# Middle rows' sums ahead of a slice's additions, row-phase taps in one run, centre taps one chunk sooner, column reads in front of column writes, two inverse row transforms in front of the even parts

## The chip, the core and the metric

The kernel runs on one core of one Trainium2 chip. The metric is the device time of one execution in microseconds (us); the shown time is the median of three runs. The engines are PE (TensorE, matrix products), DVE (VectorE), ACT (ScalarE), POOL (GpSimd) and SP (the queue that issues all transfers). Each works through its own list of instructions in order and waits on semaphores for the others.

## What is computed

For each of 16 images of 512 x 64 x 64 (float32): a 1x1 convolution to 256 channels, a 3x3 depthwise convolution, batch norm and relu; a 2-D Fourier transform; channel attention in 8 heads on the normalised spectra; a gate; two inverse transforms; a 1x1 convolution back to 512 channels and the residual. Cut from the reference:

```python
xr = jnp.einsum('bchw,oc->bohw', x, reduce_w) + reduce_b[:, None, None]
xr = lax.conv_general_dilated(xr, dw_w, (1, 1), 'SAME', feature_group_count=MID, ...)
...
xr = jax.nn.relu(xr)
fft_feat = jnp.fft.fft2(xr, norm='ortho')
...
attn = jax.nn.softmax((einsum(qn, qn) * temperature).real, axis=-1)
out = jnp.fft.ifft2(einsum(attn, qkv.real), norm='ortho').real
gated = g[:, :, None, None] * xr
fwm = jnp.fft.ifft2(fft_feat * jnp.fft.fft2(gated)).real
y = jnp.einsum('bchw,oc->bohw', concatenate([out, fwm], axis=1), post_w) + post_b[:, None, None] + x
```

## The kernel before

The images go one after the other ("batch" in the code). One ordered list of units, made by `unit_order`, is walked by PE, ACT and DVE, each doing its part of a unit in that order; SP has a loop of its own. A unit's product stands in one of three PSUM slots (`PSLOTS`) that are used in turn, so unit n can't start on PE before unit n-3 has been taken out of its slot; the `E` units use the slot of the `P` unit that follows them.

The units of an image b, and beside them the reduction and convolution of image b+1:

- **Row phase.** `T1 g` (PE transposes eight rows of the relu'd image `xr`, ACT copies the result to `pix`), `D1 g` (PE transforms rows, ACT copies it to `staged` and `half_sq`), `G g` (PE, the gram product), g = 0 to 7. `T1 0` to `T1 3` use rows of the middle of the image, `T1 4` and later ones use rows of the last quarter too, so PE waits there for the relu of all four row groups (`relu_done`). ACT does the relu of the last group, `relu(MIDDLE)`, after `D1 1`. The relu waits for the last tap of that group.
- **Taps.** A row group j (16 rows) of the next image's 3x3 convolution is a centre tap on ACT (`centre(j)`, 2 instructions) and 16 taps on DVE (`conv_step`, line 980, 8 taps for 2 channel halves), each adding into `xr`. 64 such instructions an image are spread by tables: `CONV_EARLY` (behind named `D2` and `A` units), `CONV_PER_POST` (behind the `P` units) and `ROW_TAPS` (in the row phase behind `T1`).
- **Even sums.** DVE adds each row of `xr` to its mirrored row (`even_sum`, lines 992 and 994), ACT rounds the sums (`eh`), DVE takes the rest (`el`, `even_low`, line 1038). `middle_rows` copies two rows and makes the first two blocks, which need the first three row groups.
- **Column phase.** `A k` reduces chunk k of the next image: ACT splits `x` in a high and DVE in a low half (lines 748 and 967), PE multiplies, ACT adds the bias into `padded` (line 753). `D2 g` transforms columns (from `cols`, read back from memory by SP), ACT squares the result (line 900) and copies the imaginary part (line 903), DVE makes the product spectrum `Z` from both (lines 1105 and 1107), and `D3 g` (line 610) transforms `Z` back one unit later; ACT copies that to `staged` and SP writes it out (line 408). In order: D2 0, A 2, D2 1, D3 0, A 3, D2 2, D3 1, A 4, D2 3, D3 2, D2 4, D3 3, A 5, D2 5, D3 4, D2 6, D3 5, W, D2 7, D3 6, D3 7, A 6, A 7; A 0 and A 1 stand ahead of D2 0.
- **Post phase.** `D4 i` (PE, line 725) is the inverse row transform; ACT and DVE gate it into `fxh` and `fxl` (lines 926 and 1158). `E0 i` and `E1 i` (PE, line 529) are the attention's part on half the pixels, which ACT turns round for the other half (line 835) and POOL adds (line 514). `P0 i` and `P1 i` complete the two halves of a slice; DVE adds bias and residual (line 1172), and SP stores. Behind each of these additions stand the taps of `CONV_PER_POST`; p = 2i + half counts them from 0 to 15.

In the last image there is no next one: no `A` units, no taps.

Of the kernel before, what the change touches and what calls it, by code (L numbers as in the profile page):

```python
# [26 lines left out]
CONV_EARLY = {("D2", 1): 4, ("D2", 2): 2, ("D2", 3): 3, ("D2", 4): 5, ("D2", 5): 2, ("D2", 6): 2, ("D2", 7): 2, ("A", 6): 5, ("A", 7): 3}  # L27
CONV_PER_POST = [1, 2] + [1, 3] * 6 + [2, 1]
ROW_TAPS = [3, 2, 1]
LEAD_TAPS = {3: 3, 4: 3, 5: 3, 6: 3, 7: 3}  # L30
MIDDLE = NCONV - 1
PSLOTS = 3
# [86 lines left out]
def unit_order(with_next):  # L119
# [30 lines left out]
    order += [("E0", 0), ("D4", 0), ("D4", 1), ("E1", 0), ("P0", 0), ("P1", 0)]  # L150
# [8 lines left out]
def build(nc, x, reduce_wt, dw, channel, bias_out, gate_w1t, gate_b1, gate_w2t, post_wt, fourier, signs, identity, out):  # L159
# [15 lines left out]
    with ExitStack() as ctx:  # L175
# [193 lines left out]
        def _(sp):  # L369
# [58 lines left out]
            def batch(b, last, more):  # L428
# [308 lines left out]
        def _(act):  # L737
# [65 lines left out]
            def batch(b, last):  # L803
# [15 lines left out]
                for u in (order_last if last else order):  # L819
# [61 lines left out]
                    elif kind == "A":  # L881
# [63 lines left out]
        def _(dve):  # L945
# [286 lines left out]
```

## Time and profile before

| | |
|---|---|
| median of 3 runs | 3595.88 us (3595.20 to 3596.28) |
| the profiled execution | 3597.24 us, its span 3595.4 us |
| mean granted TensorE clock | 0.954 of full |
| busy in the span | PE 3174.6 us (88%), DVE 2722.2 (76%), ACT 2018.8 (56%), POOL 450.1 (13%) |
| one image, from one D1 0 on PE to the next (1222.02 to 1441.30) | 219.28 us |

No engine is busy all the time, and PE's 88% is an average over stages with different limits. What an edit is worth is read from the stage in which it stands: which wait ends last there. All times below that have a clock time (like 1235.24) are microseconds from the start of the span; most are of the image that begins its row phase at 1215.34.

### The profile page before, as it was taken

The page shows a single profiled execution, that of the slowest core. Times are in us where ns is not written, and L with a number is a line of the kernel's source. Part 1 is how long each engine was busy: PE and PEld are TensorE (multiplying, and loading weights), DVE is VectorE, ACT ScalarE, POOL GpSimd, SP SyncE. Part 2 cuts the span into 40 slices and gives each one's busy share as a digit, 9 for nine tenths or more (in the row PEclk, how much of TensorE's full clock was granted, in tenths as well). Part 3 has the DMA queues.
Part 4 walks back from the last instruction along what each step waited for, and adds up shares of the span by engine and source line. Part 5 has one row for each costly group of instructions (what it writes and reads, how often), then busy time and mean ns, then how long its engine had stood idle before and what let it go on. Part 6 is the DMA issues. An engine that isn't in the chain of part 4 may idle for free.

```text
span 3595.4 us, 45734 instructions
## 1 busy us (share of the span) xinstructions
PE 3174.6 (88%) x17184; PEld 2326.8 (65%) x17184; DVE 2722.2 (76%) x3305; ACT 2018.8 (56%) x3251; POOL 450.1 (13%) x264
## 2 busy tenths in 40 slices
PE   5598998989989899898998989899898998989979
PEld 4357576675866658576575766758666585665738
DVE  6679686896868878687796868968688786877933
ACT  4554746556465564755647465564655647556452
POOL 0002020020201103011020200202012030110202
PEclk9799999999999999999999999999999999999989
DMA  4256565565655666566565655656556665565656
GB/s 142 84 179 217 182 199 176 180 206 191 208 185 190 185 208 194 187 198 193 173 222 188 196 179 182 205 183 212 175 185 191 207 199 182 190 190 193 198 171 199
DMA packets 539355, 676.38 MB, mean 188 GB/s; under 512 B 46944, under 2 KB 440320, under 8 KB 539136
## 3 DMA queue, kind: packets, MB, share of 16 engines
q1 hardware_dynamic: 539136, 673.46, 59.0%
q8 instruction: 138, 2.26, 0.3%
q14 instruction: 81, 0.66, 0.1%
HBM read 404.90 MB, written 268.44 MB: 187 GB/s over the span
## 4 chain that ended last, share of the span: by engine, by line
DVE 45%; PE 38%; ACT 9%; issue 7%; DMA 1%; SPq 0%; DVEq 0%; ACTq 0%
PE pslot L529 26%; DVE xr L980 25%; DVE xs L1172 7%; PE pslot L725 3%; DVE fxl L967 3%; PE pgram L692 2%; DVE Z L1105 2%; DVE fxl L1158 2%; DVE Z L1107 2%; PE pslot L610 1%; ACT fxh L748 1%; PE pslot L572 1%; ACT staged L859 1%; DVE el L1038 1%; PE pslot L592 1%
## 5 line engine op out<-in xcount | busy, mean ns | idle before, releaser
L980 DVE SCALAR_TENSOR_TENSOR xr<-padded,dw_sb,xr 128x1024 f32<-128x1024 f32 x1024 | 1433.5, 1450 | 1.5
L514 POOL TENSOR_TENSOR xs<-xs,turned 128x512 f32<-128x512 f32 (+1 forms) x256 | 448.8, 1756 | 3136.4 <-ACT turned L836 3115.1
L967 DVE TENSOR_TENSOR fxl<-xs,fxh 128x1024 fp32r<-128x1024 f32 x256 | 307.8, 1222 | 274.1 <-ACT fxh L748 273.9
L748 ACT ACTIVATE fxh<-xs 128x1024 fp32r<-128x1024 f32 x256 | 269.3, 1058 | 347.2 <-PE pslot L529 347.2
L835 ACT ACTIVATE turned<-pslot 128x504 f32<-128x504 f32 (+1 forms) x256 | 148.0, 578 | 543.6 <-PE pslot L529 543.6
L529 PE MATMUL pslot<-fxh,wrh 128*128 128x512 f32 x1024 | 418.2, 408 | 22.9 <-DVE fxl L967 22.8
L1172 DVE SCALAR_TENSOR_TENSOR xs<-pslot,po_b,xs 128x512 f32<-128x512 f32 x512 | 359.2, 742 | 104.2 <-PE pslot L529 104.2
L529 PE MATMUL pslot<-fxh,pwh 128*128 128x512 f32 x1024 | 415.3, 406 | 0.0
L529 PE MATMUL pslot<-fxl,pwh 128*128 128x512 f32 x1024 | 405.4, 396 | 0.0
L529 PE MATMUL pslot<-fxl,wrh 128*128 128x512 f32 x1024 | 405.3, 396 | 0.0
L529 PE MATMUL pslot<-fxh,wrl 128*128 128x512 f32 x1024 | 404.9, 395 | 0.0
L529 PE MATMUL pslot<-fxh,pwl 128*128 128x512 f32 x1024 | 404.7, 395 | 0.0
L529 PE MATMUL pslot<-eh,wah 128*128 128x256 f32 (+1 forms) x1152 | 334.7, 291 | 61.1 <-DVE xs L1172 22.2
L529 PE MATMUL pslot<-el,wah 128*128 128x256 f32 (+1 forms) x1152 | 323.4, 282 | 0.0
L678 PE MATMUL pslot<-ident,xr 128*128 128x128 f32 x1024 | 172.9, 327 | 169.6 <-ACT xr L768 131.4
L529 PE MATMUL pslot<-eh,wal 128*128 128x256 f32 (+1 forms) x1152 | 322.2, 282 | 0.0
L678 PEld LDWEIGHTS pslot<-ident,xr 128*128 128x128 f32 x1024 | 142.2, 169 | 277.9 <-ACT xr L768 145.9
L610 PE MATMUL pslot<-Z,dft 64*128 64x512 f32 x960 | 262.7, 632 | 63.6 <-DVE Z L1107 63.6
L529 PEld LDWEIGHTS pslot<-eh,wah 128*128 128x128 f32 x1152 | 219.6, 191 | 95.2 <-issue 48.2
L592 PE MATMUL pslot<-cols,dft 128*64 128x512 f32 x960 | 252.1, 612 | 16.8 <-DMA cols<-rows_to_columns 16.7
L529 PEld LDWEIGHTS pslot<-fxh,wrh 128*128 128x128 f32 x1024 | 192.5, 188 | 110.3 <-issue 68.3
L1158 DVE SCALAR_TENSOR_TENSOR fxl<-pslot,gate,fxh 128x512 fp32r<-128x512 f32 x256 | 179.8, 743 | 97.0 <-ACT fxh L926 97.0
(104 smaller groups left out, 5089.1 us busy)
## 6 DMA issues: line engine op xcount, KB each, us to landing
xs<-in_x SPq DMA_DIRECT2D x128, 1024.0 KB, 7.0
xs<-in_x SPq DMA_DIRECT2D x480, 256.0 KB, 4.0
out_y<-xs SPq DMA_DIRECT2D x480, 256.0 KB, 2.8
rows_to_columns<-staged SPq DMA_DIRECT2D x256, 256.0 KB, 3.7
cols<-rows_to_columns SPq DMA_DIRECT2D x128, 512.0 KB, 4.8
columns_to_rows<-staged SPq DMA_DIRECT2D x128, 512.0 KB, 3.3
pix<-columns_to_rows SPq DMA_DIRECT2D x128, 512.0 KB, 4.8
xs<-in_x SPq DMA_DIRECT2D x32, 192.0 KB, 4.8
```

The costliest lines, as they stand in the source:

```text
L514: nc.gpsimd.tensor_tensor(own, own, turned[:, half, :, 0:S * n], ALU.add).then_inc(even_in[half][i % 2], 1)
L529: mm = nc.tensor.matmul(dst, w[a], v[c], start=first and n == 0, stop=last and n == 2, skip_group_check=True)
L592: mm = nc.tensor.matmul(dst, dft[:, D2, made], src, start=True, stop=True, skip_group_check=True)
L610: mm = nc.tensor.matmul(dst, dft[own, (D3RE, D3IM)[part], :], src, start=(part == 0), stop=(part == 1), skip_group_check=True)
L678: mm = nc.tensor.transpose(pslot[:, k, C * n + P * t:C * n + P * (t + 1)], xr[:, t, r:r + 2, :].rearrange("p a w -> p (a w)"), ident[:])
L725: mm = nc.tensor.matmul(dst[:, :, n, :], back[:, i % 2, C * n + P * t:C * n + P * (t + 1)], m, start=(n == 0), stop=True, skip_group_check ...
L748: nc.scalar.activation(fxh[:, tiles, :], xs[:, k % 2, tiles, :], ACT.Copy).then_inc(x_high, 1)
L835: nc.scalar.activation(dst[:, :, 0:n, 1:S], src[:, :, 3:(3 - n if n < 4 else None):-1, S - 1:0:-1], ACT.Copy)
L967: nc.vector.tensor_tensor(fxl[:, tiles, :], xs[:, k % 2, tiles, :], fxh[:, tiles, :].bitcast(F32), ALU.subtract).then_inc(x_low, 1)
L980: nc.vector.scalar_tensor_tensor(out=conv_out(t, j), in0=conv_view(t, j, tap), scalar=dw_sb[:, t, tap:tap + 1], in1=conv_out(t, j), op0=AL ...
L1158: low = nc.vector.scalar_tensor_tensor(out=fxl[:, CT * (i % 2) + t, :], in0=pslot[:, k, CH * t:CH * (t + 1)], scalar=gate[:, t:t + 1], in1 ...
L1172: add = nc.vector.scalar_tensor_tensor(out=xs[:, i % 2, o, :], in0=pslot[:, k, CH * m:CH * (m + 1)], scalar=po_b[:, o:o + 1], in1=xs[:, i ...
```

## The change

Six things change.

1. `middle_rows` of the next image is issued behind the taps of p = 13 (after P1 6) and no longer behind those of p = 14, thus ahead of P0 7's addition. p = 14 has one tap, where it had two.
2. The row phase has 4 taps, all at T1 0, ahead of both `even_low`, where it had 3, 2 and 1 at T1 0, T1 1 and T1 2.
3. `centre(j)` stands behind A 1, A 3, A 5 and A 7; it stood behind A 2, A 4, A 6 and A 7. The taps of a row group that don't read its last row below no longer wait for the chunk under them (`below`, at tap 10 of 16).
4. `CONV_EARLY` gives D2 0 four taps, D2 4 three (five before) and A 7 four (three before).
5. SP issues the read of columns g+2 ahead of the write of columns g-1.
6. D4 0 and D4 1 stand in front of E0 0 in the order of the units.

```diff
-CONV_EARLY = {("D2", 1): 4, ("D2", 2): 2, ("D2", 3): 3, ("D2", 4): 5, ... ("A", 6): 5, ("A", 7): 3}
-CONV_PER_POST = [1, 2] + [1, 3] * 6 + [2, 1]
-ROW_TAPS = [3, 2, 1]
+CONV_EARLY = {("D2", 0): 4, ("D2", 1): 4, ("D2", 2): 2, ("D2", 3): 3, ("D2", 4): 3, ... ("A", 6): 5, ("A", 7): 4}
+CONV_PER_POST = [1, 2] + [1, 3] * 6 + [1, 1]
+ROW_TAPS = 4
+LOWEST = sum(t // 3 < 2 for t in TAPS) * 2
...
-    order += [("E0", 0), ("D4", 0), ("D4", 1), ("E1", 0), ("P0", 0), ("P1", 0)]
+    order += [("D4", 0), ("D4", 1), ("E0", 0), ("E1", 0), ("P0", 0), ("P1", 0)]
...
                 for g in range(NG):
-                    if g >= 1:
-                        write_columns(g - 1, b, last)
                     if g + 2 < NG:
                         wait_filled(sp, ("D2", g), b, last)
                         read_tiles(cols, columns, g + 2, cols_full)
+                    if g >= 1:
+                        write_columns(g - 1, b, last)
...
-                        if i in (2, 4, 6, 7):
+                        if i % 2 == 1:
                             wait_emptied(act, ("A", i), b)
-                            centre({2: 0, 4: 1, 6: 2, 7: 3}[i])
+                            centre(i // 2)
...
-            def conv_step(n, base, centre_base, chunks=None):
+            def conv_step(n, base, centre_base, below):
...
-                    if chunks is not None:
-                        c = min(2 * j + 2, NCH - 1)
-                        dve.wait_ge(emptied[c % PSLOTS], c // PSLOTS + 1)
+                if n % CONV_OPS == LOWEST and j < NCONV - 1:
+                    below(2 * j + 2)
...
                     if kind == "T1":
+                        if i == 0:
+                            for n in range(CONV_OPS * NCONV - ROW_TAPS, CONV_OPS * NCONV):
+                                conv_step(n, CONV_OPS * NCONV * b, CT * NCONV * b, below)
                         if i in (1, 2):
                             even_low(i - 1)
-                        if i < len(ROW_TAPS):
-                            for _ in range(ROW_TAPS[i]):
-                                conv_step(row_tap[0], CONV_OPS * NCONV * b, CT * NCONV * b)
-                                row_tap[0] += 1
...
-                            if p == 2 * NCH - 2:
+                            if p == 2 * NCH - 3:
                                 middle_rows(b + 1)
```

The lines of the new file are higher by one up to the relu and the taps (L981 there is L980 here) and by six or seven behind (L1178 is L1172, L1045 is L1038).

DVE at the end of the post phase and in the head of the row phase, before: `xs` is the addition of P0 7 and then of P1 7, `xr<-padded` are taps, `Z<-xr` even sums, `el` the two `even_low`.

```order
L1172 SCALAR_TENSOR_TENSOR xs<-pslot,po_b,xs 128x512 x2
L980 SCALAR_TENSOR_TENSOR xr<-padded,dw_sb,xr 128x1024 x2
L1000 COPY xr<-xr 128x2x64
...
L994 TENSOR_TENSOR Z<-xr 128x16
L1172 SCALAR_TENSOR_TENSOR xs<-pslot,po_b,xs 128x512 x2
L980 SCALAR_TENSOR_TENSOR xr<-padded,dw_sb,xr 128x1024 x4
L1038 TENSOR_TENSOR el<-Z,eh 128x1024
L980 SCALAR_TENSOR_TENSOR xr<-padded,dw_sb,xr 128x1024 x2
L1038 TENSOR_TENSOR el<-Z,eh 128x1024
L980 SCALAR_TENSOR_TENSOR xr<-padded,dw_sb,xr 128x1024
```

The same place of DVE with the change.

```order
L1001 COPY xr<-xr 128x2x64
...
L995 TENSOR_TENSOR Z<-xr 128x16
L1178 SCALAR_TENSOR_TENSOR xs<-pslot,po_b,xs 128x512 x2
L981 SCALAR_TENSOR_TENSOR xr<-padded,dw_sb,xr 128x1024
L1178 SCALAR_TENSOR_TENSOR xs<-pslot,po_b,xs 128x512 x2
L981 SCALAR_TENSOR_TENSOR xr<-padded,dw_sb,xr 128x1024 x5
L1045 TENSOR_TENSOR el<-Z,eh 128x1024 x2
```

Between P0 7's addition and the last tap there stood nine taps, the middle rows and both `el`; there stand six taps.

ACT from A 1 (the first `padded`) to the square of D2 1 (the last `half_sq`), before: `xr<-padded` is the centre tap, the first `half_sq` the square of D2 0.

```order
L753 ACTIVATE padded<-pslot,cv 128x8x64 x2
L900 ACTIVATE half_sq<-pslot 128x1024
L903 ACTIVATE im<-pslot 128x512
L825 ACT_TABLE_LOAD
L825 ACTIVATE gexp<-psmall,ng_b 128x1 x2
L748 ACTIVATE fxh<-xs 128x1024 x2
L753 ACTIVATE padded<-pslot,cv 128x8x64 x2
L761 ACTIVATE xr<-padded,dw_sb 128x1024 x2
L900 ACTIVATE half_sq<-pslot 128x1024
```

The same place of ACT with the change.

```order
L754 ACTIVATE padded<-pslot,cv 128x8x64 x2
L762 ACTIVATE xr<-padded,dw_sb 128x1024 x2
L901 ACTIVATE half_sq<-pslot 128x1024
L904 ACTIVATE im<-pslot 128x512
L826 ACT_TABLE_LOAD
L826 ACTIVATE gexp<-psmall,ng_b 128x1 x2
L749 ACTIVATE fxh<-xs 128x1024 x2
L754 ACTIVATE padded<-pslot,cv 128x8x64 x2
L901 ACTIVATE half_sq<-pslot 128x1024
```

The centre tap stood in front of the square of D2 1 and stands in front of that of D2 0. In the same way it moves from D2 3's square to D2 2's, and from A 6 to the front of D2 5's.

DVE behind D2 0 with the change; before, the `fxl` of A 3's chunk followed the two copies that end D2 0.

```order
L1119 COPY Z<-half_sq 2x256
L1120 COPY Z<-half_sq 2x256
L981 SCALAR_TENSOR_TENSOR xr<-padded,dw_sb,xr 128x1024 x4
L968 TENSOR_TENSOR fxl<-xs,fxh 128x1024 x2
L1111 TENSOR_TENSOR Z<-half_sq 128x512
```

Four taps now stand between D2 0's product and that `fxl`.

## Rows read from the trace of the kernel before

**Rows 1.** The page: busy time and share of the span of each engine.
```profile
PE 3174.6 (88%) x17184; PEld 2326.8 (65%) x17184; DVE 2722.2 (76%) x3305; ACT 2018.8 (56%) x3251; POOL 450.1 (13%) x264
```

**Rows 2.** Windows: head of a row phase, and a post phase: start:end length, busy times.
```profile
1213.00:1236.00 23.00, 12.53 (x79) 8.19 (x78) 20.38 (x23) 11.49 (x14) 0.14 (x1) 0.84 0.55 182
...
1346.00:1433.00 87.00, 84.56 (x529) 74.74 (x528) 77.79 (x75) 38.01 (x86) 29.16 (x16) 1.00 0.63 200
```

**Rows 3.** Waits over the whole span: engine, line, waited for: us, times, longest.
```profile
PE pslot L678 <- ACT xr L768: 131.4, 17, 41.1
...
PE pslot L610 <- DVE Z L1107: 63.6, 46, 3.0
...
PE pslot L592 <- DMA cols<-rows_to_columns: 16.7, 17, 2.7
```

**Rows 4.** Timeline of PE, row phase: start, us, what, [idle before, releaser].
```profile
1222.02 1.99 PE L572 MATMUL pslot<-pix,dft 64*64 64x512 f32 x8 [4.77 <-DVE xs L1172]
...
1235.24 1.97 PE L678 MATMUL pslot<-ident,xr 128*128 128x128 f32 x8 [5.70 <-ACT xr L768]
```

**Rows 5.** Timeline of DVE, head of the row phase.
```profile
1215.46 2.47 DVE L980 SCALAR_TENSOR_TENSOR xr<-padded,dw_sb,xr 128x1024 f32<-128x1024 f32 x2
1217.85 0.21 DVE L1000 COPY xr<-xr 128x128 f32<-128x128 f32 x1
...
1220.56 1.40 DVE L1172 SCALAR_TENSOR_TENSOR xs<-pslot,po_b,xs 128x512 f32<-128x512 f32 x2
1221.88 4.86 DVE L980 SCALAR_TENSOR_TENSOR xr<-padded,dw_sb,xr 128x1024 f32<-128x1024 f32 x4
1226.66 1.21 DVE L1038 TENSOR_TENSOR el<-Z,eh 128x1024 fp32r<-128x1024 f32 x1
...
1231.33 1.27 DVE L980 SCALAR_TENSOR_TENSOR xr<-padded,dw_sb,xr 128x1024 f32<-128x1024 f32 x1
```

**Rows 6.** Timeline of ACT, row phase: end of D1 1, then the relu.
```profile
1227.60 0.68 ACT L862 ACTIVATE half_sq<-pslot,sign 128x512 f32<-128x512 f32 x1
1232.63 1.24 ACT L768 ACTIVATE xr<-xr,bn_b,bn_s 128x1024 f32<-128x1024 f32 x1 [4.36 <-DVE xr L980]
```

**Rows 7.** Timeline of ACT, column phase: centre(0), squares of D2 1, 2 and 5.
```profile
1280.49 2.19 ACT L761 ACTIVATE xr<-padded,dw_sb 128x1024 f32<-128x1024 f32 x2
1282.59 1.00 ACT L900 ACTIVATE half_sq<-pslot 128x1024 f32<-128x1024 f32 x1
...
1290.04 1.02 ACT L900 ACTIVATE half_sq<-pslot 128x1024 f32<-128x1024 f32 x1
...
1314.35 1.02 ACT L900 ACTIVATE half_sq<-pslot 128x1024 f32<-128x1024 f32 x1
```

**Rows 8.** Timeline of DVE, column phase: end of D2 0; Z of D2 1, 2, 5.
```profile
1274.74 0.28 DVE L1114 COPY Z<-half_sq 2x256 f32<-2x256 f32 x1
...
1283.62 0.69 DVE L1105 TENSOR_TENSOR Z<-half_sq 128x512 f32<-128x512 f32 x1 [3.06 <-ACT half_sq L900]
...
1292.29 0.69 DVE L1105 TENSOR_TENSOR Z<-half_sq 128x512 f32<-128x512 f32 x1
...
1319.66 0.69 DVE L1105 TENSOR_TENSOR Z<-half_sq 128x512 f32<-128x512 f32 x1
```

**Rows 9.** Timeline of PE: D3 5 of an earlier image; D3 3 and D3 5.
```profile
666.54 1.99 PE L610 MATMUL pslot<-Z,dft 64*128 64x512 f32 x8 [2.85 <-DVE Z L1107]
...
1304.44 1.99 PE L610 MATMUL pslot<-Z,dft 64*128 64x512 f32 x8 [1.31 <-DVE Z L1107]
...
1321.01 3.51 PE L610 MATMUL pslot<-Z,dft 64*128 64x512 f32 x8 [2.50 <-DVE Z L1107]
```

**Rows 10.** Timeline of DVE: the taps behind A 7.
```profile
1340.89 9.65 DVE L980 SCALAR_TENSOR_TENSOR xr<-padded,dw_sb,xr 128x1024 f32<-128x1024 f32 x8
```

**Rows 11.** Timeline of PE: A 3's first product.
```profile
1282.03 0.50 PE L529 MATMUL pslot<-fxh,wrh 128*128 128x512 f32 x1
```

**Rows 12.** Timeline of PE: E1 0.
```profile
1353.28 0.36 PE L529 MATMUL pslot<-eh,wah 128*128 128x256 f32 x1 [1.10 <-DVE fxl L1158]
```

More of the change, by code:

```diff
@@ L26 @@
 CONV_OPS = len(TAPS) * 2
-CONV_EARLY = {("D2", 1): 4, ("D2", 2): 2, ("D2", 3): 3, ("D2", 4): 5, ("D2", 5): 2, ("D2", 6): 2, ("D2", 7): 2, ("A", 6): 5, ("A", 7): 3}
-CONV_PER_POST = [1, 2] + [1, 3] * 6 + [2, 1]
-ROW_TAPS = [3, 2, 1]
+CONV_EARLY = {("D2", 0): 4, ("D2", 1): 4, ("D2", 2): 2, ("D2", 3): 3, ("D2", 4): 3, ("D2", 5): 2, ("D2", 6): 2, ("D2", 7): 2, ("A", 6): 5, ("A", 7): 4}
+CONV_PER_POST = [1, 2] + [1, 3] * 6 + [1, 1]
+ROW_TAPS = 4
 LEAD_TAPS = {3: 3, 4: 3, 5: 3, 6: 3, 7: 3}
 MIDDLE = NCONV - 1
+LOWEST = sum(t // 3 < 2 for t in TAPS) * 2
 PSLOTS = 3
@@ L1003, in middle_rows, with below_lead @@
                     even_sum(blk, b)
+            def below_lead(k):
+                dve.wait_ge(emptied[k % PSLOTS], k // PSLOTS + 1)
             lead = 0
@@ L1009, in _ @@
                 for _ in range(LEAD_TAPS.get(k, 0)):
-                    conv_step(lead, 0, 0, chunks=True)
+                    conv_step(lead, 0, 0, below_lead)
                     lead += 1
             for n in range(lead, CONV_OPS * MIDDLE):
-                conv_step(n, 0, 0, chunks=True)
+                conv_step(n, 0, 0, below_lead)
             middle_rows(0)
-            for n in range(CONV_OPS * MIDDLE, CONV_OPS * NCONV - sum(ROW_TAPS)):
-                conv_step(n, 0, 0, chunks=True)
+            for n in range(CONV_OPS * MIDDLE, CONV_OPS * NCONV - ROW_TAPS):
+                conv_step(n, 0, 0, below_lead)
             def batch(b, last):
@@ L1020, in batch @@
                 count = [0]
-                row_tap = [CONV_OPS * NCONV - sum(ROW_TAPS)]
                 conv_base = CONV_OPS * NCONV * (b + 1)
@@ L1024, in batch, with below @@
                 early = [0]
+                def below(k):
+                    wait_emptied(dve, ("A", k), b)
                 def step(ins, name=None, wait_for=True):
@@ L1050, in conv_early @@
                         for _ in range(CONV_EARLY.get(u, 0)):
-                            conv_step(early[0], conv_base, centre_base)
+                            conv_step(early[0], conv_base, centre_base, below)
                             early[0] += 1
@@ L1179, in batch @@
                             for n in range(conv_before(p), conv_before(p + 1)):
-                                conv_step(n, conv_base, centre_base)
-                            if p == 2 * NCH - 2:
+                                conv_step(n, conv_base, centre_base, below)
+                            if p == 2 * NCH - 3:
                                 middle_rows(b + 1)
```

## The prediction, made before the changed kernel was run

> **What bounds the kernel now.** I read the page first: PE is busy 88% of the span and DVE 76% [rows 1], so the time is made of PE's work and of PE's waits. The windows tell where the waits lie: in a post phase PE is busy 84.6 of 87.0 us, in the head of a row phase 12.5 of 23.0 [rows 2]. In the post phase only less work on PE would help. In the row and column phases it is the order in which DVE and ACT do their part.
>
> The sums of waits name three that this change touches [rows 3]. PE's transposes wait 131.4 us for ACT's relu, 41.1 of it once at the start. D3 waits 63.6 us for DVE's Z, in 46 places, about three an image. The column transforms wait 16.7 us for the columns from memory, in 17 places: that is the most that reads in front of writes can win by themselves.
>
> The timeline of PE shows the head of one row phase: D1 0 starts after 4.77 us of idle time that P1 7's addition ended, and T1 4 after 5.70 us that the relu ended [rows 4]. The relu in turn sat idle 4.36 us for a DVE tap [rows 6]. So T1 4 hangs on the last tap of the image, and the last tap on what DVE does ahead of it [rows 5].
>
> **The row phase.** DVE has no idle time between the end of P0 7's addition (1215.46) and the end of the last tap (1231.33 + 1.27 = 1232.6) [rows 5]. In this time it does nine taps, the middle rows (1217.85 to 1220.56, 2.71 us), P1 7's addition (1220.56 to 1221.88, 1.32) and two `el`. A tap is 4.78 / 4 = 1.20 (1221.88 to 1226.66). An `el` is 1.14: from 1226.66 to 1231.33 there are two `el` and two taps, 4.67 - 2.39 = 2 x 1.14.
>
> With the change six taps remain and both `el` stand behind them. Three taps (3.6) and two `el` (2.3) leave the chain: the last tap ends 5.9 us earlier, at 1226.7. The middle rows are only moved, 2.71 us ahead of P0 7's addition. That holds back P0 7's slot and so T1 1, which needs that slot, to 1218.2. The cover is PE's wait for P1 7's addition: D1 0 can't start before it. That addition comes one tap sooner, so D1 0 goes from 1222.0 to 1220.8. Were this cover gone, T1 1 would cost up to 2.7.
>
> What is late next is ACT. It does the relu behind D1 1, whose last copy starts at 1227.60 and takes about 0.6 to the next instruction [rows 6], so 1228.2; that moves with D1 0 by 1.2, to 1227.0. The relu then starts at 1227.0 and not at 1232.63, and T1 4 starts 5.6 us earlier. From the relu on ACT runs the same list as before, so I let the rest follow unshortened. The upper bound is the 5.9 of the taps. The lower is 4.6: PE now waits once ahead of T1 1 and once ahead of D1 0, and eight products behind a wait took 1.97 or 1.99 in these rows [rows 4]; one such group more ahead of D1 1 is up to 1.0. I take 5.6, the value that the rows give without it.
>
> This counts for the 15 images after the first: 15 x 5.6 = 84. In the first image the taps run without additions between them and their number ahead of the relu is the same; only the two `el` leave: 2.3.
>
> **The column phase.** Taps move from where DVE is full to where it was idle: after D2 0 it ended at 1275.0 and waited for ACT and PE until D2 1's Z at 1283.62, but for two `fxl` [rows 8]. Four taps (4.8) go there, and D2 4 loses two (2.4). But the centre taps move with them, and a centre pair is 2.1 to 2.2 us on ACT (1280.49 to 1282.59) in front of a square [rows 7].
>
> - D2 0: its square and so its Z come 2.2 later. DVE ends D2 0 at 1277.2 and four taps at 1282.0, and only then makes the `fxl` of A 3, at 1283.2; PE came to A 3 at 1282.03 [rows 11]. A 3 starts 1.2 late, D2 1's Z at 1284.2, 0.6 late.
> - D2 2: its square began at 1290.04 and ended 1.2 before DVE came to it at 1292.29 [rows 7, 8]. Put 1.2 (A 3) and 2.2 (centre) on it, less the 1.2: DVE's Z comes 2.2 late.
> - D3 3 waits for DVE's Z of D2 3, directly behind. So it starts 2.15 late, and its idle time grows from 1.31 [rows 9] by 2.15 less the 1.2 that PE is late already: 2.3.
> - D2 4 has two taps fewer: -2.4. DVE is back at the old time, 1319.5 for D2 5's Z (1319.66 before [rows 8]).
> - D2 5: its square began at 1314.35 [rows 7]; A 5 is 2.15 late behind D3 3 and centre(2) puts 2.2 on top: 1318.7, so Z at 1319.8 and D3 5 0.1 late.
>
> So two taps won are given back by the centre taps: -0.1 an image, 15 images, -2. The columns come sooner, but D3 5 waits for DVE's Z and not for them; I count that edit at nothing. Its price without this cover is the 16.7 us above. The bounds of this stage: if the squares were hidden, 2.4 is won, and 1.3 more where D3 5 no longer waits 2.5 and falls to half clock; then some 2.3 an image on the mean.
>
> Here the clock may decide. D3 5's eight products took 3.51 after 2.50 us of idle time and 1.99 after 2.85, and D3 3's 1.99 after 1.31 [rows 9]: about the same wait is followed by either of the two levels of 1.2 and 2.4 GHz. The new wait ahead of D3 3 is 2.3, that ahead of D3 5 becomes 1.2. I take it that the loss moves from the one to the other, net zero; the bound is 1.5 an image if every D3 3 falls. The Trainium skill, "TensorE: Matmul & The Clock Gate", section "What's actually happening", says that the slow level is the default and that activity lifts it; by that rule any longer wait is a risk, and D3 3 would fall each time, 15 x 1.5 = 22 on top. The rows agree in one of two cases, so this is a rival and not the forecast.
>
> **The start of the post phase.** D4 0 and D4 1 now fill the time in which E0 0 waited for A 7's slot. E1 0 waits for DVE to empty D4 0's slot [rows 12]. DVE ended eight taps at 1340.89 + 9.65 = 1350.5 [rows 10]; a ninth ends at 1351.7, and the two `fxl` of D4 0 (1.4) at 1353.1, where E1 0 started at 1353.28. Nothing won, nothing lost. In the post phase itself the taps per addition are the same up to p = 13. The middle relu of group 2 is one step earlier on ACT, which isn't on the path there.
>
> **The last image** has no taps in its column phase. Its reads come earlier; E0 0 no longer runs while PE waits for the columns' way through memory. No row here prices either alone; both happen once, and I count them at zero against each other.
>
> **Sum.** 84 + 2.3 - 2 = 84 us off. The profiled execution is 3597.24 (its span plus 1.8), so 3513; it lies 1.4 above the median of the runs, so I forecast 3512.
>
> **The rivals.**
> - *The centre taps are hidden* and the column phase wins too, 2.3 an image: 3512 - 15 x 2.4 = 3476. For it speaks that ACT is busy only 56% [rows 1]; against it that DVE reached D2 2's Z only 1.2 after its square [rows 7, 8].
> - *Half clock at D3 3* each time: 3512 + 22 = 3534. This is what the skill's rule, above, would make of it; rows 9 speak for it in one of two cases.
> - *The relu isn't what PE waits for once the taps are early*: ACT's row of copies behind a slower PE, or the next image's first chunk, which ACT splits right behind T1 3, holds T1 4 and all behind it. Then only D1 0's 1.2 an image remains: 3596 - 15 x 1.2 = 3578. Against it: D1 1's copy was over 4.36 before the relu [rows 6].
> - *Slower than before*: the squares behind the centre taps are on the path at all three places, 3 x 2.2 and A 3's 1.2 = 7.8 an image with the two taps bringing nothing because PE, not DVE, has become late. It ends slower as soon as this loss exceeds the 5.6; at 7.8 it is 3596 + 15 x 2.2 - 2 = 3627. Against it: between D2 3 and D2 5 DVE was full, so two taps fewer must show.
>
> **Chances.** Forecast 0.60, hidden centre taps 0.17, half clock 0.12, relu not binding 0.07, slower 0.04. The first four are faster by more than 0.2% (7 us, about what a measurement of this kernel can tell from no change), but for 0.02 that I leave for a relu case in which nothing remains: faster 0.94, same 0.02, slower 0.04. The range of 8 in 10 takes the forecast's bounds (4.6 to 5.9 an image: 3527 to 3507), the half clock whole and most of the hidden case: 3480 to 3540.
>
> **What the changed profile would show.** T1 4's idle time falls from 5.70 to about 1.2, and the time from D1 0 to T1 4 from 13.2 to 8.8. The relu has no idle time for a tap, or under 0.3. D1 0 waits 1.2 less, T1 1 newly waits about 2. In the column phase A 3 waits 1.2 for `fxl`, DVE waits for D2 2's square about 1.7, D3 3 waits 2.3 and D3 5 1.2. E1 0 waits 1.3 more than it did, in place of E0 0. I am wrong if T1 4 still waits over 3 us, or if D3 3 to D3 7 take another time than before by more than 2 us.

## The result, and the profile after

| | median | runs | ratio to the kernel before [95% interval] |
|---|---|---|---|
| before | 3595.88 us | 3589.36 to 3601.34 (11) | |
| changed | 3585.55 us | 3579.18 to 3587.26 (11) | 0.9971 [0.9962, 0.9980] |

The change wins 10 us where 84 were forecast. The profiled execution took 3584.1 us, its span 3582.3, at a mean granted clock of 0.948 (0.954 before). The page has more PE time than before, for the same number of products:

```profile
PE 3205.2 (89%) x17184; PEld 2350.1 (66%) x17184; DVE 2731.9 (76%) x3305; ACT 2007.6 (56%) x3251; POOL 438.3 (12%) x264
```

Against [rows 1] PE is 30.6 us busier and has the same 17184 instructions. The products have become longer, at a lower granted clock; the rows below show where.

**The row phase** has the waits that were forecast. PE's timeline, image that begins its row phase at 1211.61 (start, us, what, idle time before and what ended it), answers to [rows 4]:

```profile
1211.61 1.03 PE L679 MATMUL pslot<-ident,xr 128*128 128x128 f32 x8
1214.70 1.09 PE L679 MATMUL pslot<-ident,xr 128*128 128x128 f32 x8 [2.06 <-DVE xs L1178]
1217.21 1.98 PE L573 MATMUL pslot<-pix,dft 64*64 64x512 f32 x8 [1.42 <-DVE xs L1178]
1219.13 1.97 PE L679 MATMUL pslot<-ident,xr 128*128 128x128 f32 x8
1221.03 1.99 PE L573 MATMUL pslot<-pix,dft 64*64 64x512 f32 x8
...
1227.17 1.09 PE L679 MATMUL pslot<-ident,xr 128*128 128x128 f32 x8 [1.11 <-ACT xr L769]
```

T1 1 newly waits 2.06, D1 0 1.42 in place of 4.77, T1 4 1.11 in place of 5.70. ACT's timeline shows the relu directly behind the last copy of D1 1, where it sat idle 4.36 us before [rows 6]:

```profile
1224.00 0.68 ACT L863 ACTIVATE half_sq<-pslot,sign 128x512 f32<-128x512 f32 x1
1224.57 1.24 ACT L769 ACTIVATE xr<-xr,bn_b,bn_s 128x1024 f32<-128x1024 f32 x1
```

D1 0 and T1 2 take 1.98 and 1.97, at half clock, where 1.09 is the full one; they did so in most images before. But D1 1, on whose copy the relu now hangs, takes 1.99 (at 1221.03). In the image from which the forecast was read it took 1.09; PE's timeline of the kernel before:

```profile
1225.52 1.09 PE L572 MATMUL pslot<-pix,dft 64*64 64x512 f32 x8
```

That was one of the better images: in images 1 to 14 D1 1 took 1.58 on the mean before, and takes 1.86 now.

**The column phase** has the new waits of the forecast. PE's timeline, A 3, D3 3 and D3 5 (answers to [rows 9] and [rows 11]):

```profile
1275.10 0.47 PE L530 MATMUL pslot<-fxh,wrh 128*128 128x512 f32 x1 [1.03 <-DVE fxl L968]
...
1298.57 3.53 PE L611 MATMUL pslot<-Z,dft 64*128 64x512 f32 x8 [2.40 <-DVE Z L1113]
...
1314.73 1.99 PE L611 MATMUL pslot<-Z,dft 64*128 64x512 f32 x8 [1.18 <-DVE Z L1113]
```

DVE's timeline: the Z of D2 2, whose square stands behind centre(1) (answers to [rows 8]), the nine taps behind A 7 ([rows 10]), and `fxl` of both D4:

```profile
1286.43 0.69 DVE L1111 TENSOR_TENSOR Z<-half_sq 128x512 f32<-128x512 f32 x1 [1.68 <-ACT half_sq L901]
...
1333.10 10.85 DVE L981 SCALAR_TENSOR_TENSOR xr<-padded,dw_sb,xr 128x1024 f32<-128x1024 f32 x9
1343.87 2.72 DVE L1164 SCALAR_TENSOR_TENSOR fxl<-pslot,gate,fxh 128x512 fp32r<-128x512 f32 x4
```

**The start of the post phase** is where the time went. PE's timeline from E1 0 on (answers to [rows 12]):

```profile
1345.42 0.36 PE L530 MATMUL pslot<-eh,wah 128*128 128x256 f32 x1 [2.77 <-DVE fxl L1164]
1345.61 0.28 PE L530 MATMUL pslot<-el,wah 128*128 128x256 f32 x1
...
1346.47 0.41 PE L530 MATMUL pslot<-el,wah 128*128 128x256 f32 x1
...
1352.23 0.63 PE L530 MATMUL pslot<-fxh,pwl 128*128 128x512 f32 x1
...
1353.24 0.39 PE L530 MATMUL pslot<-fxh,pwl 128*128 128x512 f32 x1
```

E1 0's first products run at the upper level; 0.7 us later the same product takes 0.41 in place of 0.28, and those of P0 0 take 0.63 in place of 0.39, until 1352.6. Windows of the row phase to T1 4 and of E1 0 to E0 1, after (start:end, length, busy us of PE, PEld, DVE, ACT, POOL, granted clock, DMA):

```profile
1211.60:1227.20 15.60, 11.01 (x66) 5.98 (x64) 13.85 (x17) 10.69 (x14) 0.00 (x0) 0.78 0.69 226
1345.40:1357.00 11.60, 11.58 (x49) 10.21 (x50) 3.71 (x5) 0.56 (x2) 1.00 (x1) 0.71 0.02 6
```

and the second of these in the kernel before:

```profile
1353.28:1361.70 8.42, 8.42 (x48) 7.34 (x49) 3.91 (x5) 0.76 (x3) 1.01 (x1) 1.00 0.03 10
```

The same work takes 11.6 us and not 8.42, at a granted clock of 0.71 and not 1.00, with PE busy all the time in both. The waits of the whole span say where it came from (answers to [rows 3]; the 16.7 us for the columns are gone from this list; D2 0's own wait for them, 6.0 us in 2 places before and 6.1 now, stays):

```profile
PE pslot L679 <- ACT xr L769: 70.8, 17, 41.0
...
PE pslot L611 <- DVE Z L1113: 65.0, 47, 2.6
...
PE pslot L530 <- DVE fxl L1164: 41.1, 15, 2.8
PE pslot L530 <- DVE fxl L968: 40.0, 19, 19.0
```

The relu's wait lost 60 us; E1 0 now waits 15 times, up to 2.8 us, for `fxl`.

The stages of an image, each the mean over images 1 to 14 (of 0 to 15) of the time between two starts on PE's timeline, in us. "E1 0 to E0 1" holds E1 0, P0 0 and P1 0; "rest" is from E0 1 to the next T1 0.

| kernel | median | T1 0 to T1 4 | T1 4 to D2 0 | D2 0 to W | W to E1 0 | E1 0 to E0 1 | rest | image |
|---|---|---|---|---|---|---|---|---|
| before | 3595.88 | 19.76 | 34.96 | 53.51 | 29.03 | 8.66 | 72.98 | 218.90 |
| changed | 3585.55 | 15.39 | 34.69 | 54.81 | 28.76 | 11.56 | 73.05 | 218.26 |
| e1 | 3581.59 | 14.94 | 35.45 | 54.92 | 31.70 | 8.42 | 73.02 | 218.46 |
| e2 | 3572.87 | 15.40 | 35.99 | 53.75 | 27.57 | 12.12 | 72.99 | 217.84 |
| e3 | 3569.90 | 14.79 | 34.81 | 53.69 | 29.29 | 12.67 | 73.02 | 218.27 |
| e5 | 3538.34 | 15.17 | 35.25 | 54.07 | 29.43 | 8.43 | 73.03 | 215.39 |
| e4 | 3515.07 | 14.95 | 34.57 | 53.46 | 29.42 | 8.65 | 73.02 | 214.07 |
| e6 | 3501.65 | 14.70 | 34.86 | 53.12 | 28.76 | 8.43 | 73.07 | 212.94 |
| e7 | 3498.06 | 14.18 | 35.15 | 53.13 | 28.74 | 8.43 | 73.04 | 212.67 |
| e8 | 3591.65 | 19.83 | 34.92 | 53.40 | 28.86 | 8.44 | 73.00 | 218.45 |
| e9 | 3503.26 | 14.18 | 35.69 | 53.03 | 28.87 | 8.43 | 73.03 | 213.23 |
| e10 | 3522.99 | 14.74 | 34.59 | 53.11 | 30.58 | 8.43 | 73.03 | 214.49 |
| e11 | 3522.36 | 14.18 | 34.97 | 53.20 | 29.85 | 8.43 | 73.03 | 213.66 |
| e12 | 3461.73 | 14.19 | 35.05 | 50.69 | 28.85 | 8.43 | 73.05 | 210.26 |

Changed against before: 4.4 won in the row phase and 0.3 behind it, 1.3 lost in the column phase, 0.3 won up to E1 0, 2.9 lost behind it. That is 0.64 an image, 9 us over 14 images; the last image wins 6.2, and the second T1 0 comes 2.0 later than before.

### The profile page after: what moved, and what is told of

The parts are those of the page before. It is cut to its first block, busy times and chain, and to the rows that moved or that the text cites. A ratio compares the mean times of both kernels' runs of the same rounds, so it can differ in the third digit from the quotient of the medians.

```text
span 3582.3 us, 45781 instructions
## 1 busy us (share of the span) xinstructions
PE 3205.2 (89%) x17184; PEld 2350.1 (66%) x17184; DVE 2731.9 (76%) x3305; ACT 2007.6 (56%) x3251; POOL 438.3 (12%) x264
## 4 chain that ended last, share of the span: by engine, by line
DVE 45%; PE 36%; ACT 13%; issue 6%; DMA 1%; SPq 0%; DVEq 0%; ACTq 0%
DVE xr L981 25%; PE pslot L530 23%; DVE xs L1178 8%; PE pslot L573 3%; ACT fxh L749 3%; PE pgram L693 3%; PE pslot L611 3%; DVE fxl L968 2%; DVE fxl L1164 2%; ACT xr L762 2%; PE pslot L679 2%; DVE Z L1113 2%; DVE Z L1111 2%; ACT padded L754 1%; PE pslot L726 1%
## 5 line engine op out<-in xcount | busy, mean ns | idle before, releaser
L981 DVE SCALAR_TENSOR_TENSOR xr<-padded,dw_sb,xr 128x1024 f32<-128x1024 f32 x1024 | 1448.4, 1464 | 1.7 <-DVE nmax L1145 0.2
L515 POOL TENSOR_TENSOR xs<-xs,turned 128x512 f32<-128x512 f32 (+1 forms) x256 | 437.0, 1708 | 3135.2 <-ACT turned L837 3113.0
L1178 DVE SCALAR_TENSOR_TENSOR xs<-pslot,po_b,xs 128x512 f32<-128x512 f32 x512 | 358.5, 740 | 151.5 <-PE pslot L530 151.2
L530 PE MATMUL pslot<-fxh,pwh 128*128 128x512 f32 x1024 | 424.7, 415 | 0.0
L530 PE MATMUL pslot<-eh,wah 128*128 128x256 f32 (+1 forms) x1152 | 345.1, 300 | 64.3 <-DVE fxl L1164 41.1
L611 PE MATMUL pslot<-Z,dft 64*128 64x512 f32 x960 | 277.6, 666 | 65.0 <-DVE Z L1113 65.0
L530 PE MATMUL pslot<-el,wah 128*128 128x256 f32 (+1 forms) x1152 | 334.6, 291 | 0.0
L530 PE MATMUL pslot<-eh,wal 128*128 128x256 f32 (+1 forms) x1152 | 334.0, 292 | 0.0
L679 PEld LDWEIGHTS pslot<-ident,xr 128*128 128x128 f32 x1024 | 134.9, 162 | 271.6 <-ACT xr L769 85.3
L530 PEld LDWEIGHTS pslot<-eh,wah 128*128 128x128 f32 x1152 | 230.6, 200 | 90.2 <-DVE xs L1178 42.6
L726 PE MATMUL pslot<-dft,pix 128*128 128x128 f32 x2048 | 249.5, 277 | 7.5 <-DMA pix<-columns_to_rows 7.5
```

The source lines that it names most:

```text
L515: nc.gpsimd.tensor_tensor(own, own, turned[:, half, :, 0:S * n], ALU.add).then_inc(even_in[half][i % 2], 1)
L530: mm = nc.tensor.matmul(dst, w[a], v[c], start=first and n == 0, stop=last and n == 2, skip_group_check=True)
L611: mm = nc.tensor.matmul(dst, dft[own, (D3RE, D3IM)[part], :], src, start=(part == 0), stop=(part == 1), skip_group_check=True)
L679: mm = nc.tensor.transpose(pslot[:, k, C * n + P * t:C * n + P * (t + 1)], xr[:, t, r:r + 2, :].rearrange("p a w -> p (a w)"), ident[:])
L726: mm = nc.tensor.matmul(dst[:, :, n, :], back[:, i % 2, C * n + P * t:C * n + P * (t + 1)], m, start=(n == 0), stop=True, skip_group_check ...
L981: nc.vector.scalar_tensor_tensor(out=conv_out(t, j), in0=conv_view(t, j, tap), scalar=dw_sb[:, t, tap:tap + 1], in1=conv_out(t, j), op0=AL ...
```

## The experiments

Two theories stood at the start. **Theory A, the clock:** the schedule won what was forecast, and TensorE gave it back at half clock behind the new waits. **Theory B, lateness:** the waits themselves, made by the ninth tap and the centre taps, hold PE. "Filled" kernels let PE multiply the identity by itself, into a PSUM half that nobody reads, while it would wait; that starts nothing sooner and can only keep the engine active.

**e1, E0 0 in front of D4 again.**

```diff
-    order += [("D4", 0), ("D4", 1), ("E0", 0), ("E1", 0), ("P0", 0), ("P1", 0)]
+    order += [("E0", 0), ("D4", 0), ("D4", 1), ("E1", 0), ("P0", 0), ("P1", 0)]
```

> The changed kernel with E0 0 again in front of D4 0 and D4 1; all else stays changed. Theory A (clock): what the change loses at the start of the post phase is TensorE's clock. In the changed kernel PE stands 2.74 us in one piece ahead of E1 0, and E1 0 to E0 1 then takes 11.6 us at half clock and not 8.4. With E0 0 in front, E1 0 starts as late as it does now (28.8 behind W, since nine taps and the fxl gate it), but the wait is again in two pieces, about 1.4 ahead of E0 0 and 1.1 ahead of E1 0, and the clock stays: 3585 - 15 x 3.1 = 3538 us. Theory B (lateness): the ninth tap behind A 7 holds E1 0, and the order does not matter: 3585 us, within 5.

Measured: 3581.59 us, 0.9958 [0.9940, 0.9976]. The time is theory B's, the reason is not. PE's timeline of e1, E0 0 to E1 0:

```profile
685.09 0.36 PE L530 MATMUL pslot<-eh,wah 128*128 128x256 f32 x1 [1.41 <-issue]
...
686.72 0.42 PE L530 MATMUL pslot<-el,wah 128*128 128x256 f32 x1
...
688.92 5.95 PE L726 MATMUL pslot<-dft,pix 128*128 128x128 f32 x32
695.58 0.36 PE L530 MATMUL pslot<-eh,wah 128*128 128x256 f32 x1 [0.70 <-DVE fxl L1164]
```

E1 0 to E0 1 is back at 8.42, as expected; but the clock now fell earlier, in the middle of E0 0, and both D4 take 5.95 us where 3.82 is the full clock's. The half clock moved to other work. It did so in all 15 images, behind a wait of 1.41 us behind which the kernel before holds the upper level.

**e2, eight taps.**

```diff
-... ("A", 6): 5, ("A", 7): 4}
-CONV_PER_POST = [1, 2] + [1, 3] * 6 + [1, 1]
+... ("A", 6): 5, ("A", 7): 3}
+CONV_PER_POST = [1, 2] + [1, 3] * 6 + [1, 2]
```

> The changed kernel with three taps behind A 7 (eight with those of A 6) and two behind the addition of p = 14, as before the change; D4 0 and D4 1 stay in front of E0 0. Theory A (clock): the wait ahead of E1 0 is 1.2 us shorter, 1.5 in place of 2.74. If that is short enough for the clock, 15 x (1.2 + 3.1) = 65 are won at E1 0 and 15 x 1.2 = 18 given back at D1 0, which waits for P1 7's addition behind one tap more: 3538 us. If the clock falls at 1.5 too, then 3585. Theory B (lateness): 1.2 won at E1 0, 1.2 lost at D1 0: 3585 us.

Measured: 3572.87 us, 0.9946 [0.9931, 0.9960]; between the two. The wait ahead of E1 0 is 1.55, and the clock falls behind it all the same (12.12 from E1 0 to E0 1; 14 of 15 images). A shorter wait in this place isn't enough. The column phase is 1.1 shorter than the changed kernel's, though the edit doesn't touch it: D3 3, behind the same wait of 2.40, is at half clock in 4 of 15 images here and in 14 there.

```profile
1126.99 0.55 PE L530 MATMUL pslot<-eh,wah 128*128 128x256 f32 x1 [1.55 <-DVE fxl L1164]
1127.34 0.41 PE L530 MATMUL pslot<-el,wah 128*128 128x256 f32 x1
```

**e3, the column phase as before.** The tables of centre taps and taps of the kernel before, with `("D2", 7): 4` and `("A", 7): 4`.

```diff
-                        if i % 2 == 1:
+                        if i in (2, 4, 6, 7):
                             wait_emptied(act, ("A", i), b)
-                            centre(i // 2)
+                            centre({2: 0, 4: 1, 6: 2, 7: 3}[i])
```

> The changed kernel with the centre taps behind A 2, A 4, A 6 and A 7 and the column phase's taps as before the change; the three taps that this leaves over stand behind A 7 (one, as in the change) and D2 7 (two, where DVE is idle 3.84 us). Theory A (clock and centre taps): D3 3's wait falls from 2.40 to 1.31 and its eight products take 1.99 and not 3.5; D2 0 to W takes 53.0 to 53.5 and not 55.0: 15 x 1.5 to 2.0 off, 3559 us; E1 0 is still at half clock. Rival: the half clock goes on to D3 5, which then waits 2.5 again, in most images: 15 x 0.5 off, 3578 us.

Measured: 3569.90 us, 0.9942 [0.9927, 0.9957], single executions between 3564.8 and 3584.0; the profiled one is near the upper end. D3 3 waits 1.31 and holds the upper level. D3 5 waits 3.13 and is fully or partly at half clock in 8 of 15 images; PE's timeline of e3, D3 5 in two images:

```profile
1095.82 3.78 PE L611 MATMUL pslot<-Z,dft 64*128 64x512 f32 x8 [3.13 <-DVE Z L1113]
...
1315.48 2.43 PE L611 MATMUL pslot<-Z,dft 64*128 64x512 f32 x8 [3.13 <-DVE Z L1113]
```

So both the theory and its rival hold in part: 1.1 an image came back, not 1.5 to 2.0, and in this execution as much was lost again behind E1 0 (12.67 to E0 1, where the changed kernel takes 11.56).

**e5, the wait ahead of E1 0 filled.**

```diff
+                        if u == ("E1", 0) and not last:
+                            for n in range(16):
+                                nc.tensor.matmul(pgram[:, P * (2 + n % 2):P * (3 + n % 2)], ident[:], ident[:],
+                                                 start=True, stop=True, skip_group_check=True)
                         post_even(i, int(kind[1]))
```

> The changed kernel, and PE does 16 more products of 128x128 (on the identity, into an unused half of the gram bank) ahead of E1 0, in the time in which it waits there: about 2.0 us of work in a wait of 2.74. Nothing starts sooner by it. Theory A (clock): the wait left is under 1 us, the clock stays at its upper level, E1 0 to E0 1 takes 8.4 in place of 11.6: 3538 us, faster by adding work. Theory B (lateness, or anything but the clock): 3585 us or more.

Measured: 3538.34 us, 0.9852 [0.9837, 0.9867]. PE's timeline of e5:

```profile
1114.99 3.82 PE L719 MATMUL pgram<-ident 128*128 128x128 f32 x32
1118.56 0.36 PE L530 MATMUL pslot<-eh,wah 128*128 128x256 f32 x1
1118.77 0.28 PE L530 MATMUL pslot<-el,wah 128*128 128x256 f32 x1
```

A product is two instructions, so the filling was 3.8 us and not 2.0: E1 0 starts 0.67 later than without it, and the kernel is 47 us faster. E1 0 to E0 1 is 8.43 in every image. This alone decides between the theories at this place: later, and faster. (3538 agrees with the expected number partly by luck: D3 3 also held the upper level in 7 of 15 images, against 0.7 lost to the filling.)

**e4, the row phase's part alone**, that is e1 and e3 together.

> The changed kernel with both other parts undone: E0 0 in front of D4 0 (as in e1) and the column phase's centre taps and tap table as in e3. What is left of the change are the row phase's taps and middle rows, SP's order, and the three taps behind D2 7 and A 7. By the waits alone (T1 4 4.3 sooner an image, nothing lost in the column phase) it should take 3596 - 15 x 4.3 = 3531 us. If the clock falls after the same waits as in e1 (there at E0 0, whose wait is the one of the kernel before to 0.01 us), it loses 3 an image again: about 3575 us.

Measured: 3515.07 us, 0.9758 [0.9723, 0.9792]: 70 us faster than the whole change, and faster than the waits alone gave. E0 0 waits 1.40 and E1 0 1.10, as before, and the clock holds behind both in 12 of 15 images, where it fell in e1 behind the same 1.41. So either of the two parts by itself brings the half clock to the start of the post phase: with only the order of D4 undone (e1) or only the column phase (e3) it stands there in 15 of 15 images, with both undone in 3, and in the kernel before in 2.

**e6, D3 3 and E1 0 filled; e7, all longer waits filled; e8, the kernel before filled.**

```diff
+                FILL = {("T1", 1): 9, ("D1", 0): 6, ("T1", 4): 4, ("D3", 3): 10, ("D3", 5): 5, ("E1", 0): 12}
                 for u in (order_last if last else order):
                     kind, i = u
+                    for n in range(FILL.get(u, 0) if not last else 0):
+                        bank, begins = (pgram, fresh[0]) if kind in ("T1", "D1") else (psmall, True)
+                        nc.tensor.matmul(bank[:, 2 * P:3 * P], ident[:], ident[:], start=begins, stop=True,
+                                         skip_group_check=True)
...
```

> The changed kernel with products on the identity (10 ahead of D3 3, 12 ahead of E1 0; one takes 0.23 us in the trace of e5, so 2.3 us in a wait of 2.40 and 2.8 in one of 2.74). Nothing starts sooner. Clock theory: both groups run at the upper level in every image, D2 0 to W takes 53.0 and E1 0 to E0 1 8.4; e5 had D3 3 at half clock in 8 of 15 images and E1 0 0.67 late, so 3538 - 8 x 1.9 - 15 x 0.6 = 3514 us. Rival: the clock falls somewhere else instead (row phase), and 3530 to 3538 stay.

> The changed kernel with products on the identity in all the longer waits of PE, each about as long as the wait: 9 ahead of T1 1, 6 ahead of D1 0, 4 ahead of T1 4, 10 ahead of D3 3, 5 ahead of D3 5, 12 ahead of E1 0. Clock theory: no half clock is left in rows and columns; the row phase loses its groups of 1.97 to 1.99 (up to 1.3 an image to T1 4 and as much behind): an image takes about 212.5 and the kernel 3495 us (3485 to 3510). Rival (the waits of the change's own schedule are what is lost, not the clock): not under 3530.

> The kernel before with the same filling of its own waits: 20 products ahead of D1 0, 23 ahead of T1 4, 5 ahead of D3 3, 10 ahead of D3 5, 6 ahead of E0 0, 4 ahead of E1 0. It shows what the change is worth when the clock is held up in both. Clock theory: before it the half clock stood mostly behind long waits that end elsewhere (T1 4) and in four D3 5, so little is won, 3570 to 3588 us, and the difference to e7 is 75 to 95, near the 84 forecast from the waits. Rival: the change's schedule is worth little by itself; the difference to e7 is under 40.

Measured: e6 3501.65 us, 0.9729 [0.9706, 0.9751]; e7 3498.06, 0.9723 [0.9700, 0.9746]; e8 3591.65, 0.9985 [0.9973, 0.9997]. The reason is theory A's in all three. Two of the numbers missed: e6 is 12 us faster than expected, and e8 lies 4 us above the 3570 to 3588 expected; the filling wins 4 us there. D3 3 behind its filling, PE's timeline of e6:

```profile
1267.92 2.50 PE L649 MATMUL psmall<-ident 128*128 128x128 f32 x20
1270.38 1.99 PE L612 MATMUL pslot<-Z,dft 64*128 64x512 f32 x8
```

e7's PE timeline (T1 1, D1 0 and T1 4) has no 1.97 left there:

```profile
1188.59 1.09 PE L687 MATMUL pslot<-ident,xr 128*128 128x128 f32 x8
...
1191.10 1.09 PE L574 MATMUL pslot<-pix,dft 64*64 64x512 f32 x8
...
1199.67 1.09 PE L687 MATMUL pslot<-ident,xr 128*128 128x128 f32 x8 [1.42 <-ACT xr L777]
```

In e8 T1 4 still comes 19.91 behind T1 0, since DVE's last tap holds it whatever PE does meanwhile:

```profile
1217.00 1.91 PE L686 MATMUL pslot<-ident,xr 128*128 128x128 f32 x16
1218.74 4.63 PE L648 MATMUL pgram<-ident 128*128 128x128 f32 x40
...
1236.91 1.09 PE L686 MATMUL pslot<-ident,xr 128*128 128x128 f32 x8 [1.83 <-ACT xr L776]
```

With the clock held up in both (but for the last image, where nothing is filled), the change is worth 3591.65 - 3498.06 = 93.6 us, against 84 forecast. The clock cost the kernel before 4 us and the changed one 87.

**e9, e4 filled; e10, e1 with D3 3 alone filled; e11, e7 with the writes in front of the reads.** e9 has `("D3", 3): 5, ("D3", 5): 13, ("E0", 0): 6, ("E1", 0): 4` beside the row phase's three; e10 has `{("D3", 3): 10}`; e11 undoes the edit of SP's loop.

> e4 (row phase and SP's order of the change; column phase and the place of E0 0 as before) with the waits filled as in e7: 9 products ahead of T1 1, 6 ahead of D1 0, 4 ahead of T1 4, 5 ahead of D3 3, 13 ahead of D3 5, 6 ahead of E0 0, 4 ahead of E1 0. It prices the centre taps with their table and the move of D4, with the clock held up. The prediction said -0.1 and 0 an image for the two. Clock theory: they are worth nothing as work, 3498 us within 6, as e7, and what they did to the time was done through the clock. Rival: they cost or win by themselves over 1 us an image: under 3483 or over 3513.

> e1 (the change with E0 0 in front of D4 0) with 10 products filling D3 3's wait and nothing else filled. It is to settle why e1 won nothing: there the clock fell in the middle of E0 0, behind a wait of 1.41 us behind which it holds in the kernel before and in e4. Theory A: what comes ahead decides, the fall at D3 3 and where the image then stands; with D3 3 at the upper level E0 0 and D4 hold it too in most images: 3581 - 15 x (1.9 + 2.9) = 3510, up to 3525 us. Theory B: E0 0 falls in this schedule by itself: 3581 - 15 x 1.9 = 3553 us.

> e7 with SP's writes of columns again in front of its reads; all else as e7. It prices that edit, with the clock held up. The prediction counted it at nothing and put its bound at the 16.7 us for which D2 waited for the columns. Theory: D2's wait comes back on the way of PE (D2 6 waited 0.58 in the image shown, ahead of D3 5's wait for DVE) but is hidden there: 3498 us, within 5. Rival: the wait is on the path: up to 3515.

Measured: e9 3503.26 us, 0.9743 [0.9727, 0.9760], 5 from e7: as work, the centre taps with their table and the move of D4 are worth about nothing (0.10 and 0.13 an image in their stages).

e10 3522.99, 0.9802 [0.9787, 0.9816]: theory A's range by its time, but only in part by its reason. With D3 3 at the upper level E0 0 and D4 hold it in 5 of 15 images; in 10 they still lose part or all. PE's timeline of e10, E0 0 and both D4 in two successive images:

```profile
673.69 0.36 PE L530 MATMUL pslot<-eh,wah 128*128 128x256 f32 x1 [1.40 <-issue]
676.97 4.90 PE L734 MATMUL pslot<-dft,pix 128*128 128x128 f32 x32
...
888.40 0.36 PE L530 MATMUL pslot<-eh,wah 128*128 128x256 f32 x1 [1.41 <-issue]
891.15 3.82 PE L734 MATMUL pslot<-dft,pix 128*128 128x128 f32 x32
```

e11 3522.36, 0.9805 [0.9787, 0.9823]: the rival, and past its bound: reads in front of writes are worth 24 us here. PE's timeline of e11, D2 7 behind W:

```profile
1084.89 1.94 PE L594 MATMUL pslot<-cols,dft 128*64 128x512 f32 x8 [0.96 <-DMA cols<-rows_to_columns]
```

It is not D2 6 but D2 7 that waits, behind D3 5, where no wait for DVE covers it: W to E1 0 takes 29.85 and not 28.74. In the last image, which has no other work to put in between, D2 0 to W takes 34.72 and not 28.59; D2 3, D2 5 and D2 7 wait 5.2 us together for the columns there, and not at all in e7.

**e12, a version to beat both.**

```diff
                         nc.scalar.activation(im[:], pslot[:, k, CH:2 * CH], ACT.Copy).then_inc(im_ready, 1)
+                        if i == 0 and not last:
+                            wait_emptied(act, ("A", 1), b)
+                            centre(0)
...
+CONV_EARLY = {("D2", 0): 2, ("D2", 1): 4, ("D2", 2): 2, ("D2", 3): 3, ("D2", 4): 3, ("D2", 5): 2, ("D2", 6): 2, ("D2", 7): 4, ("A", 6): 5, ("A", 7): 4}
```

> A version to beat both: e9 with centre(0) on ACT behind the square and the imaginary part of D2 0, and not in front, two taps of D2 4 moved to D2 0, and 3 products ahead of D3 5 in place of 13. In the prediction's own terms: the 2.4 of the two taps are won and no square is held up by a centre tap, so D3 5's wait of 3.13 falls to about 0.7: 15 x 2.4 = 36 less than e9, 3462 us. Rival: DVE waits for centre(0) and makes A 3's fxl late, or the table load and the gate's exponentials behind it hold ACT's next split: then 1.0 to 1.5 of the 2.4 are lost, 3480.

Measured: 3461.73 us, 0.9631 [0.9617, 0.9646]. D2 0 to W takes 50.69, 2.34 less than in e9. D3 5 starts directly behind three products of filling, with no wait left:

```profile
1272.61 0.94 PE L649 MATMUL psmall<-ident 128*128 128x128 f32 x6
1273.48 1.99 PE L612 MATMUL pslot<-Z,dft 64*128 64x512 f32 x8
```

It beats the changed kernel by 124 us.

## Why the prediction was wrong

- **The row phase** (5.6 an image): the mechanism was right and the size was off by the clock. The relu stands behind D1 1's copy, T1 4 waits 1.11 (1.2 forecast), T1 1 2.06 (2). But D1 0 to T1 4 took 9.96 and not 8.8, since D1 1 ran at half clock (1.99, where the forecast's image has 1.09) and T1 2 for all of its time (1.97, 1.66 there). The step is "I take 5.6, the value that the rows give without it": the group at half clock was named and left out, and 4.4 were won, below the lower bound of 4.6. With the clock held it is 19.83 to 14.18 = 5.65 (e8, e7), and D1 0 to T1 4 8.57. (D1 0's own wait fell from 4.77 to 1.42 and not by 1.2, since T1 1's 2.06 now lies ahead of it.)
- **The column phase** (-0.1): each wait came as forecast: A 3 1.03 (1.2), the square of D2 2 1.68 (1.7), D3 3 2.40 (2.3), D3 5 1.18 (1.2). The step that failed is "I take it that the loss moves from the one to the other, net zero". D3 3 fell to half clock in 14 of 15 images, where D3 5 had in 4; that is the rival "half clock at D3 3", and the stage lost 1.3 an image. The mark "D3 3 to D3 7 take another time by more than 2 us" was set, and not passed: 26.4 on the mean, 27.5 before.
- **The rule of the Trainium skill** ("TensorE: Matmul & The Clock Gate", section "What's actually happening"), that the slow level is the default and activity lifts it, stood beside that rival. The trace agrees: 3.53 behind 2.40 us of idle time, and e6, with activity put into that wait, 1.99 in every image. That D3 3 "would fall each time" is more than the runs bear out: behind the same 2.40 it held the upper level in 11 of e2's 15 images and 7 of e5's.
- **The start of the post phase** ("Nothing won, nothing lost"): this is the failed step that cost most. E1 0 did start where forecast, 28.76 behind W. The two waits of 1.40 and 1.10 became one of 2.77, and the forecast asked only when E1 0 starts and not at which clock what follows it runs. What follows are 11.6 us in which PE is never idle: 2.9 an image, 44 us. e5 shows it: E1 0 later and 47 us won. That D4 stands in front is not the cause by itself: in e1, with the order undone, the clock falls at E0 0, and next to nothing is won (4 us); only with the column phase undone too does it hold (e4). The range, 3480 to 3540, has room for the half clock at D3 3 in every image and for none here.
- **SP's reads** (counted at nothing): wrong in size. The forecast looked at D3 5 as cover; the column wait that matters is D2 7's, behind it. With the clock held it is worth 24 us (e11), over the bound of 16.7. That was the sum of D2's waits in the kernel before, most of them D2 6's ahead of D3 5's wait; it doesn't bound another schedule. In e11 W to E1 0 is 1.1 an image longer (29.85, 28.74), and D2 0 to W 6.1 in the last one.
- **The first and the last image**: the first won its 2.3 (T1 0 to T1 4 26.83 to 24.57) and lost it again in the new waits of its column and post phases. The last won 4.7 up to D2 0, as the others; from there the reads won 3.7 (D2 0 to W 33.96 to 30.26) and W to E1 0 lost 2.2 (23.03 to 25.18). That D4 in front cost these 2.2 isn't shown: e8, whose last image has the list of the kernel before, takes 24.63 there, and e3, with D4 in front, 23.70. The two counted at zero against each other are so far worth the reads' 3.7 and something not known.
- **The rival "relu not binding"**, whose 3578 is near the measured time, is not what happened; the relu's wait fell by 60 us.

In sum, the forecast of the schedule holds in its main term: with the clock held, T1 0 to T1 4 wins 87 us over all images (e7 against e8), where 86 were forecast for the row phase. That the whole, 93.6, is near 84 too is in part luck, since 24 of it hang on SP's edit, counted at nothing: without it 69 would be left (e11 against e8). The forecast went wrong where it priced the new waits by their length alone: on the mean the changed kernel takes 3.1 an image longer than e7 behind E1 0, 1.7 in the column phase and 1.2 up to T1 4. What is **not settled** is what makes the clock fall behind a wait in one image and hold behind the same wait in another: e1, e4 and e10 have the same 1.40 to 1.41 ahead of E0 0 and the same list of PE from W on, with half clock in 15, 1 and 10 of 15 images.

## What to carry to other kernels

Price a reordering twice: what starts when, and at which clock the work behind each new or merged wait runs; where PE is busy all the time, that second price is paid in full. To tell the two apart, fill the waits with products that write where nobody reads, in both kernels, and compare those: here that turned 10 us into 94. Where a tap or a copy is to come sooner, try it behind the square on which the next product hangs and not in front: in e12 the first centre tap stands so, and the two taps moved from D2 4 to D2 0 won 2.34 an image.

## What the runs showed of the hardware

- Adding 3.8 us of work to PE per image made the kernel 47 us faster (e5). The clock fell behind waits of 1.41 (e1), 1.55 (e2), 2.40 and 2.77 us, and behind the 1.10 ahead of E1 0 in 2 of 15 images of the kernel before. It held behind 1.40 in the kernel before, behind 2.40 in 11 of e2's 15 images and behind 3.12 in 7 of e3's: no length of a wait divides the two here.
- The fall does not come with the wait: E1 0's first products after 2.77 us ran at the upper level, and those 0.7 us later at the lower. The Trainium skill, in the same section as above, says that what sets the clock runs freely and does not start anew with the kernel; the same wait in the same place with either level agrees with that.
- Four schedules (changed, e1, e2, e3) whose stages differ by up to 4 us come out at 217.8 to 218.5 us an image, and e5's images alternate near 213.8 and 216.2 (765.41 to 981.30 and 1200.05 to 1413.91 in its T1 0 starts are 215.89 and 213.86), but for one of 218.75. The shorter ones are those in which D3 3 holds the upper level. Why it does so in about every second one, no run here says.
- Filling the kernel before changed its mean granted clock from 0.954 to 0.981 and its time by 4 us: here the mean clock did not tell what was to be won. T1 4, at half clock in every image before, comes no sooner in e8 at the full one, since DVE's last tap ends its wait.
